# A loop of six attention rounds, written out on all five engines

## The diff under test

The loops over the six rounds, one for each engine, become Python loops: the instructions of the six rounds are emitted one after the other, and `i`, which was a register, is a number. With it the semaphore values (`at(G, ...)`) and the slices (`bass.ds(G, 1)`) become constants. Some helpers test whether `G` is an integer that equals 0; in group 0's written-out round they are called only for steps at which that test changes nothing. The order of the work on each engine and its waits are otherwise as before.

```diff
@@ SyncE
-            with sp.Fori(0, (GROUPS - 2) // BUFS) as i:
+            for i in range((GROUPS - 2) // BUFS):
                 for n in range(BUFS):
                     round_(i * BUFS + n, n, 2)
@@ GpSimd
-            with pool.Fori(0, (GROUPS - 2) // BUFS) as i:
+            for i in range((GROUPS - 2) // BUFS):
                 for n in range(BUFS):
                     round_(i * BUFS + n, n, 2)
@@ ScalarE
-            with act.Fori(0, (GROUPS - 2) // BUFS) as i:
+            for i in range((GROUPS - 2) // BUFS):
                 for n in range(BUFS):
                     round_(i * BUFS + n, n)
@@ VectorE
-            with dve.Fori(0, (GROUPS - 2) // BUFS) as i:
+            for i in range((GROUPS - 2) // BUFS):
                 for n in range(BUFS):
                     round_items(i * BUFS + n, n, RING)
@@ TensorE
-            with pe.Fori(0, (GROUPS - 2) // BUFS) as i:
+            for i in range((GROUPS - 2) // BUFS):
                 for n in range(BUFS):
                     round_(i * BUFS + n, n, RING)
```

## What the kernel has to compute

```python
q, k, v = (split_heads(x @ W.T) for W in (Wq, Wk, Wv))     # 2 x 16 x 1024 x 8
attn = softmax(einsum('bhqd,bhkd->bhqk', q, k) * 128 ** -0.5)
attn = attn + rel_bias_table[i - j + 1023]                 # clipped at the table's end
out = einsum('bhqk,bhkd->bhqd', attn, v)
out = layer_norm(out) * ln_gamma + ln_beta
```

## Where the time went without the edit

| | before |
|---|---|
| time, median of 3 runs | 734.91 us (734.35 to 736.75) |
| the profiled execution's own time | 739.95 us |
| its span | 738.1 us |
| PE busy | 678.5 us (92%), 3302 matmuls |
| DVE busy | 534.6 us (72%) |
| ACT busy | 381.4 us (52%) |
| POOL busy | 104.7 us (14%) |
| mean granted clock of TensorE | 0.963 |
| instruction queues (two) | 54 packets, 0.69 MB |

### One profiled run, no edit

The page is one execution under the profiler, slowest core; times in us unless marked ns, Lnnn a source line. Parts: engine busy times, 40 slices in busy tenths (PEclk is TensorE's granted clock), DMA queues, the critical chain, the costliest instruction groups (busy, mean ns, idle before and its releaser), DMA issues.

```text
span 738.1 us, 10734 instructions
## 1 busy us (share of the span) xinstructions
PE 678.5 (92%) x3302; PEld 267.5 (36%) x3302; DVE 534.6 (72%) x956; ACT 381.4 (52%) x687; POOL 104.7 (14%) x100
## 2 busy tenths in 40 slices
PE   6998999999787799999999899999999998988997
PEld 4453545444343122232332222332322322324543
DVE  5579787648699858868868758868788688308744
ACT  3734223325012146757767557766667677882231
POOL 5920211001037110020020020020100202002000
PEclk9999999999779679999999899999999999999999
DMA  8000000001213112012011030030020000000000
GB/s 254 4 0 0 2 0 1 1 0 39 93 65 104 58 39 85 2 49 75 6 56 63 22 103 3 18 100 8 32 91 3 1 1 2 2 1 0 1 28 28
DMA packets 21414, 26.61 MB, mean 36 GB/s; under 512 B 3312, under 2 KB 12016, under 8 KB 21360
## 3 DMA queue, kind: packets, MB, share of 16 engines
q1 hardware_dynamic: 20496, 25.39, 10.7%
q0 software_dynamic: 144, 0.52, 0.2%
q10 hardware_dynamic: 720, 0.00, 0.1%
HBM read 21.52 MB, written 4.19 MB: 35 GB/s over the span
## 4 chain that ended last, share of the span: by engine, by line
PE 70%; DVE 19%; ACT 4%; issue 2%; DMA 2%; DVEq 1%; POOL 1%; SPq 1%; POOLq 0%; ACTq 0%
PE banks L1432 18%; PE banks L1355 16%; PE banks L1418 14%; DVE negmax L1032 6%; PE banks L1158 6%; PE banks L1236 4%; PE banks L1279 3%; PE banks L1369 2%; PE banks L1227 2%; PE banks L1171 2%; DVE arena L890 1%; ACT arena L735 1%; DVE arena L940 1%; DVE stats L787 1%; PE banks L1382 1%
## 5 line engine op out<-in xcount | busy, mean ns | idle before, releaser
L1032 DVE TENSOR_REDUCE negmax<-banks 128x1 f32<-128x1024 f32 x256 | 301.2, 1218 | 71.0 <-PE banks L1355 69.6
L735 ACT ACTIVATE arena<-banks 128x512 f32<-128x512 f32 x512 | 271.9, 601 | 149.1 <-PE banks L1418 145.6
L1355 PE MATMUL banks<-arena 72*128 72x512 bf16 x512 | 162.6, 403 | 23.2 <-DVE negmax L1032 20.0
L1418 PE MATMUL banks<-arena 75*128 75x512 bf16 x512 | 161.7, 387 | 6.6 <-ACT arena L735 3.1
L1432 PE MATMUL banks<-arena 128*32 128x512 f32 x1024 | 139.6, 618 | 0.7 <-ACT arena L735 0.7
L1355 PEld LDWEIGHTS banks<-arena 72*128 72x128 bf16 x512 | 38.1, 100 | 164.5 <-DVE negmax L1032 75.0
L1418 PEld LDWEIGHTS banks<-arena 75*128 75x128 bf16 x512 | 48.8, 99 | 96.4 <-ACT arena L735 48.3
L1236 PE MATMUL banks<-arena,bT 128*128 128x512 f32 x128 | 60.1, 593 | 1.6 <-ACT arena L589 1.6
L499 POOL TENSOR_TENSOR rstd<-veps,neghalf 128x4 f32<-128x4 f32 (+1 forms) x24 | 27.1, 1129 | 241.7 <-DVE veps L806 189.9
L589 ACT ACTIVATE arena<-banks 128x512 f32<-128x512 f32 (+1 forms) x56 | 32.1, 595 | 50.4 <-PE banks L1158 21.5
L890 DVE TENSOR_SCALAR arena<-banks,bi 128x512 f32<-128x512 f32 x32 | 23.8, 745 | 33.0 <-PE banks L1236 33.0
(11 more groups left out here) (130 smaller groups left out, 635.6 us busy)
## 6 DMA issues: line engine op xcount, KB each, us to landing
arena<-qk_scratch SPq DMA_DIRECT2D x192, 48.0 KB
arena<-in_tab SPq DMA_DIRECT2D x8, 1024.0 KB, 6.7
qk_scratch<-arena SPq DMA_DIRECT2D x8, 384.0 KB, 2.8
out<-x SPq DMA_DIRECT2D x4, 256.0 KB, 2.3
x<-in_x SPq DMA_DIRECT2D x1, 512.0 KB, 4.6
x<-in_x POOLq DMA_DIRECT2D x1, 512.0 KB, 7.7
arena<-nm_part SPq DMA_DIRECT2D x24, 8.0 KB, 1.9
w_aT<-in_w_aT SPq DMA_DIRECT2D x1, 256.0 KB, 6.6
```

What stands on the lines that cost most here:

```text
L735: act.activation(probs[s % 2][:, h, :], score_bank(g, n), ACT.Exp, scale=SCALE).then_inc(exp_done, 1)
L1032: return dve.tensor_reduce(negmax[:, buf, k:k + 1], slot.rearrange("p a b -> p (a b)"), axis=AXX, op=ALU.max, negate=True)
L1355: last = pe.matmul(slot[:, half_, :], qs[0:STACK, buf, h, t * P:(t + 1) * P], ks[0:STACK, buf, h, half_ * HALF:(half_ + 1) * HALF], start= ...
L1418: pe.matmul(score_bank(g, n), ks[0:DEPTH, g % BUFS, h, t * P:(t + 1) * P], qs[0:DEPTH, g % BUFS, h, q * HALF:(q + 1) * HALF], start=True, ...
```

## Expected

The prediction took TensorE to set the pace in the attention rounds; removing the turn's 2.2 us gap and 3.2 us of slow matmuls gave 734.9 − 5.45 = 729.5 us, between 728.0 and 732.5 us.

## Timing with the edit

New time over old: 0.9955, so close to no change.

The written-out kernel takes 733.93 us (median of 22 runs, 730.71 to 738.24). The kernel before takes 736.76 us in 22 runs beside them (733.35 to 743.56); the three runs ahead of the prediction had a median of 734.91. The ratio is 0.9955, with a 95% interval of 0.9938 to 0.9973. That is a gain of 0.45%, or 0.0045 × 736.76 = 3.3 us, with an interval of 2.0 to 4.6 us; the two medians lie 2.83 us apart. The forecast was a gain of 5.45 us and 729.5 us.

The account below looks back on a forecast made before the run.

Parts of the forecast that it names:

- TensorE sets the pace of the rounds: In the attention rounds TensorE's matmuls run nearly back to back while VectorE and ScalarE wait; its losses lengthen the kernel.
- The gap thus costs 2.2 us: At the loop's turn TensorE idles 2.21 us before the second pass's first matmul; written out, this goes.
- the slow matmuls behind it the other 3.2 us: After TensorE's idle time at the turn, matmul pairs take 1.06 instead of 0.60 us; written out, 3.2 us go.
- nothing else in the rounds gets shorter: Apart from the turn, the rounds' matmuls, waits and transfers stay as they are, so nothing more is gained.
- waits on constants are no quicker than waits on registers: In the rounds, constant semaphore values save nothing, since the round already written out is no shorter.
- If the slow matmuls have another cause than the gap: Case at the turn: only the 2.2 us of idle time are won, giving 732.7 us; no chance of its own.
- The way to a slower kernel: TensorE stops at two places for three more rounds of instructions: 740.4 us; chance 0.04 for slower by over 0.3%.
- The base: The time of the kernel before, 734.9 us, from which the forecast subtracted the turn's 5.45 us.

## Afterwards

### Why the direction was right and the size wrong

The main cause of the gain of 3.3 us: at the loop's only turn, the jump back from its third round to its first, TensorE, which sets the pace, stops for 2.2 to 2.4 us and then runs slow matmuls that lose another 1.6 us or so. Written out, both are gone. With TensorE's loop alone kept, the kernel took 737.55 us, no less than the kernel before (ratio 1.0011, 0.9988 to 1.0034); with TensorE alone written out it took 732.69 us (ratio 0.9951, 0.9928 to 0.9973), as with all five engines written out (0.9955, 0.9938 to 0.9973).

What the round with the turn takes, beside an ordinary round of 50.72 us, by the mark that GpSimd sets once in each round:

| kernel | round with the turn | over an ordinary round |
|---|---|---|
| before, the trace that the forecast read | 56.14 us | 5.42 us |
| before, a second trace | 54.63 us | 3.91 us |
| TensorE's loop alone kept | 54.68 us | 3.96 us |
| loops kept on TensorE, VectorE and ScalarE | 54.58 us | 3.86 us |
| TensorE alone written out | 51.10 us | 0.38 us |
| all five written out | 50.72 us | 0 |

- **That TensorE sets the pace of the rounds, so that what it loses at the turn lies on the path to the end: right.** The round with the turn shrank to the 50.7 us of the other five, and the time fell; a stop of TensorE put into each of six rounds made each of them longer by the stop and the slow matmuls behind it, 3.8 us.
- **"The gap thus costs 2.2 us": right.** It was 2.21, 2.27, 2.36 and 2.23 us in the four traces in which TensorE keeps its loop, and it is gone without it.
- **"... and the slow matmuls behind it the other 3.2 us": this step failed, by its size.** The forecast took the term from one trace of one execution. That execution took 739.95 us, 5 us over the median from which the cost was then subtracted: a sign, on the table from the start, that it was not a typical one. In the other three traces with the turn it is 3.9 − 2.3 = 1.6 us, and in a kernel that stops TensorE for 2.2 us in each of six rounds without a loop it was 1.6 us six times out of six. A turn thus cost 3.9 us in three traces out of four. A gain of 3.9 us lies inside the measured interval of 2.0 to 4.6 us; one of 5.45 us does not. How often the longer slow stretch occurs (one trace out of four with the turn) these runs do not settle.
- **That nothing else in the rounds gets shorter, and that waits on constants are no quicker than waits on registers: right.** An ordinary round took 50.7 us in the loop and takes 50.72 us now, with 9207 instructions in place of 10734.
- **"If the slow matmuls have another cause than the gap, only 2.2 us are won": the cause is the gap.** Behind a stop of 2.17 us made by a wait for VectorE, with no loop in the kernel, slow matmuls appear as at the turn, and the round loses 1.6 us to them.
- **The way to a slower kernel, that three more rounds of instructions have to be brought in and TensorE stops for them: it did not happen.** The longer straight program took fewer packets on the two instruction queues (45 against 54). A small loop turned at the end of each of the six rounds added no stop: 732.22 us, and rounds of 50.71 or 50.72 us. At the far turn, in all four traces that have it, a packet of 16 KB of instructions starts 0.3 to 0.4 us before TensorE's stop; written out, that queue carries nothing there. The Trainium skill's page "Runtime: NRT & Kernel Launch", section "Instruction fetch mechanics", says that fetching ahead is purely sequential and that a taken branch to a target out of its reach waits for a fetch. The traces agree: there is no stop in the straight rounds or at a short turn, and one of 2.2 to 2.4 us at the far one.
- **The base.** Of the 733.93 − 729.5 = 4.4 us by which the time missed, 736.76 − 734.91 = 1.85 us are none of the change: the three runs that the sum started from were lower than the 22 that it was measured against. The other 2.6 us are the gain, 5.45 us forecast against 2.83 us between the medians. Either of the two alone would have left the time between the 728.0 and 732.5 us that were forecast; the two errors happened to point the same way.

Between 3.9 us and the measured 3.3 us lie 0.6 us, less than the interval. The stretch from the last mark to the end took 155.2 to 155.4 us in the four traces in which TensorE loops and 155.5 to 155.7 us in three in which it doesn't (the one with a small loop in each round among them; 157.0 us in the one with six stops). A few tenths may thus be given back there. They may belong to another slow stretch: in the layer behind the attention TensorE stops for 3.0 us in these seven traces, and from 660 to 690 us the mean granted clock is 0.89 in the three without TensorE's loop and 0.94, 0.89, 0.94 and 1.00 in the four with it, in the order of the table; the 0.89 among the four stands beside the longest of their stretches, 155.4 us. No run shows whether the change brings this about or chance does.

### What to carry to other kernels

Before writing a loop out, find its turn in the trace of the pacing engine and price the round that holds it against an ordinary one; a turn over a few instructions was free here, one over three rounds cost 2.2 us and what the clock took after it. Write out the engine that sets the pace first: here TensorE alone gave the whole gain, within the intervals. Take the stop from the trace as it is, but what the granted clock costs behind it from more than one execution, or give it a range down to half. Check that the traced execution's own time lies near the median of the timed runs before a term is taken from it, and take the base from more than three runs when the effect is under 1%.

### What the runs showed of the hardware that was not expected

- Behind a stop of about 2.2 us in the attention's dense matmul work the granted clock fell every time: ten times out of ten, four at the turn and six at the stops put in. The cost was 1.6 us nine times and 3.2 us once, the latter in the first trace of the kernel before; by the clock's rows it was 3.4 us there and 1.7 us at the same place in the second trace. The Trainium skill's page "TensorE: Matmul & The Clock Gate", section "What's actually happening", says of the slow matmuls at a kernel's start that their number differs from run to run of one kernel; the two traces show the same behind a stop.
- The fall is not the rule behind every stop. Behind a stop of 3.0 us in the layer behind the attention the mean granted clock from 660 to 690 us was 0.89 in four traces, 0.94 in two and 1.00 in one, the one with the loops kept on TensorE, VectorE and ScalarE (the eighth trace, with six stops, is shifted in time and is left out). The same stop thus cost (1 − 0.89) × 30 = 3.3 us of granted clock, 1.8 us or nothing.
- Behind these ten stops the clock fell after the stop was over, while matmuls were already running: in the kernel with TensorE's loop alone five matmuls ran at full speed first (0.60 us a pair), and the slow ones came 1.2 us behind the stop's end.
- At the place of its own far turn, with TensorE alone written out, ScalarE stood idle for 2.10 us, for 1.6 us of them with its input ready, and the round lost only 0.4 us: ScalarE then took seven tiles in a row.
- The first round's mark, ahead of any turn, fell between 270.4 and 273.9 us in the eight traces, though the loop starts only at about 262 us. That is as much as the whole effect, so a single time of one execution tells little of it. The 22 runs of the kernel after go from 730.71 us at a mean granted clock of 0.973 to 738.24 us at 0.957.
